# A perceiver block on one core: the first table of expert blocks computed later, two gathers issued earlier

## The chip, the core and the metric

One core of a Trainium2 chip runs the whole kernel as one program. A core has five engines with instruction streams of their own: the matrix engine (PE, with its weight loads shown apart as PEld), VectorE (DVE), ScalarE (ACT), GpSimd (POOL) and SyncE (SP). An engine works through its stream in order; streams meet only at semaphores. SP and POOL also issue the DMA transfers: SP the plain ones, POOL the gathers and scatters through a list of row numbers. The metric is device microseconds (us) of one execution, the median of several runs.

## The reference

Input x has 32 batches of 32 tokens of width 256; the context has 257 rows for each batch. Three residual steps follow each other, each on a layer norm (LN) of x:

```
x = x + cross_attention(LN(x), context, mask)      # 16 heads of 16
x = x + (1-dw) * Wo(rms_norm(att_0 - dw*att_1) v)  # self-attention in 32 tokens, 8 heads, two maps
n = LN(x)
p = softmax(n @ router.T); keep the best 2 of 8 experts, renormalise
x = x + sum_e p[e] * (down_e(silu(gate_e(n)) * up_e(n)))   # each with its bias
```

All arithmetic is in float32. The output is x, 1024 rows of 256.

## The kernel before

The 1024 tokens are 8 tiles (T = 8) of 128 rows, a tile is 4 batches. A loop runs over the tiles; in step t it does cross-attention for tile t, self-attention for tile t-1 (names `attend_...`) and the routing of tile t-2 (names `close_...`): x2, its norm xn2, the router's logits, the two chosen experts, the rank of each token within its expert. After the loop, `attend_...(T)` and `close_...(T)`, `close_...(T+1)` are left for the last two tiles. They are written out by hand, piece by piece, between the first expert blocks.

The expert part is a sparse one. SP stores xn2 of each tile to the DRAM tensor `expert_x`. POOL scatters an entry (token number, weight) for each token and each of its two experts into the list `slots` (line 593, two scatters for a tile). A block is 128 tokens of one expert; 23 blocks (NB) hold them all. Which expert a block has and where its row numbers start stands in `table`, which VectorE computes (`stage_table`, lines 1400 to 1416) from counts that PE adds up (line 839). That is done in three stages: `stage_table(0)` gives blocks 0 to 4, from the tokens of the tiles whose slots are stored by the end of the loop, `stage_table(1)` blocks 5 and 6, `stage_table(2)` the other 16.

Each block n takes this way:

- SP reads the table, loads the block's row numbers and weights (`ids`, line 408) and its two biases (line 416, 512 KB, spread over all partitions).
- POOL gathers 128 rows of `expert_x` (`gather(n)`, line 555) into one of two buffers; it waits for the ids and for the turn of block n-2.
- PE turns the rows (`block_rows`, line 847), ACT copies them (line 1135), PE multiplies by the gate and up weights (lines 863 and 872), VectorE adds the biases (lines 1424 and 1431), ACT applies silu, VectorE multiplies (line 1441), PE turns the product (line 882), ACT copies it, PE multiplies by the down weights (line 891), VectorE scales by the routing weight (line 1449).
- POOL adds the rows to the output in DRAM (`add(n)`, line 565); additions wait for each other.

The weights of all experts lie in SBUF by then. PE's stream is laid so that block n's turn stands behind block n+1's rows: gate n, up n, down n-1, rows n+1, turn n.

The order that matters here is each engine's own, as written after the loops. On VectorE `stage_table(0)` (line 1631) is first, then the inversion of the softmax sums, the copy `turn1` (line 1568), the parts of the last two tiles and `block_gate(0)`. On PE, `attend_project(T)` and a wait for the table are followed by the rows of block 0, the turns of xn1 and xn2 (line 922), the gate of block 0, and then the self-attention's matmuls `attend_qk` (line 974) and `attend_v` (line 981). Its scores (line 992) need a mask product of the queries, `q1_bd`: POOL makes one half (line 607), VectorE the other (line 1649). On POOL `close_rms` makes the factor for x2, `attend_rstd` and `close_rstd` the factors with which VectorE makes xn1 and xn2.

Of the kernel before, what the change touches and what calls it, by code (L numbers as in the profile page):

```python
# [15 lines left out]
B = 32  # L16
# [9 lines left out]
T = B * S // P  # L26
# [51 lines left out]
def perceiver_program(nc, x, ctxT, ctx_tailT, mask, wqT, wkT, wvT, columns, woT, bo,  # L78
# [3 lines left out]
    with ExitStack() as ctx:  # L82
# [399 lines left out]
        def _(pool):  # L482
# [66 lines left out]
            def gather(n):  # L549

                pool.wait_ge(ids_in[n % 3], 16 * (n // 3 + 1))
                if n >= 2:
                    pool.wait_ge(xgT_ps, n - 1)
                settle(pool)
                g.indirect_dma_start(  # L555
                    out=xg[n % 2], out_offset=None, in_=expert_x,
                    in_offset=bass.IndirectOffsetOnAxis(ap=ids_i[:, n, 0:1], axis=0)).then_inc(rows_in[n % 2], 16)

            def add(n):

                pool.wait_ge(y_ready, n + 1)
                if n >= 1:
                    pool.wait_ge(rows_added, 16 * n)
                settle(pool)
                g.indirect_dma_start(  # L565
                    out=out, out_offset=bass.IndirectOffsetOnAxis(ap=ids_i[:, n, 0:1], axis=0),
                    in_=y_rows[n % 2], in_offset=None, compute_op=ALU.add).then_inc(rows_added, 16)
# [9 lines left out]
            def close_rms(t):  # L577
                pool.wait_ge(ms_ready, t - 1)
                step(g.tensor_tensor(rms[:, :], ms[:, :], neg_half[:, 0:1], ALU.pow))
                settle(pool)  # L580
                g.tensor_scalar(rms[:, :], rms[:, :], one_m_dw[:, 0:1], None, ALU.mult).then_inc(rms_ready, 1)
# [15 lines left out]
            def attend_rstd(t):  # L597
                pool.wait_ge(var1_ready, t)
                settle(pool)
                step(g.tensor_scalar(rstd[:, :], mv[:, 1:2], LN_EPS, None, ALU.add))  # L600
                g.tensor_tensor(rstd[:, :], rstd[:, :], neg_half[:, 0:1], ALU.pow).then_inc(rstd1_ready, 1)

            def attend_queries(t, chunks):
                pool.wait_ge(qk1_evac, t)
                q4 = qk1[:, 0, :, :].rearrange("p c (b q) -> p c b q", b=BT)
                for c in range(chunks):
                    ins = g.tensor_tensor(  # L607
                        q1_bd[:, c, :, :, :],
                        q4[:, c, :, :].unsqueeze(2).to_broadcast([P, BT, HH, S]),
                        head_mask[:, :].unsqueeze(1).unsqueeze(3).to_broadcast([P, BT, HH, S]), ALU.mult)  # L610
                ins.then_inc(q1_bd_ready, 1)
# [41 lines left out]
            close_att(T)  # L653
            pool.wait_ge(pads_in, 32 * (1 + T - TA))
            pool.wait_ge(xn2_stored, 16 * TA)
            gather(0)
            close_rms(T)
            attend_rstd(T)
            close_rstd(T)
            gather(1)  # L660
            pool.wait_ge(y0_stored, 16 * TA)

            gather(2)
            attend_queries(T, 1)

            gather(3)
            close_att(T + 1)
# [5 lines left out]
            close_rstd(T + 1)  # L673
            add(1)

            add(2)

            close_slots(T + 1, last_slots_stored)
            pool.wait_ge(last_xn2_stored, 16)
            gather(5)  # L680
            add(3)
            gather(6)

            add(4)

# [12 lines left out]
        def _(pe):  # L698
# [345 lines left out]
            turn(T - 1, BT - 1, 1)  # L1044
            weigh(T - 1, BT - 1)
            attend_spread(T)
            close_weigh(T)
            close_project(T)
            attend_project(T)
            pe.wait_ge(table_ready, 1)  # L1050
            w = block_weights(0)
            block_rows(0)
            turn_rows(misc, xn1, xn1_ready, T, x1T_ps)
            turn_rows(place(T), xn2, xn2_ready, T - 1, x2T_ps)
            pe.wait_ge(experts_in, 48 * (E - LATE))
            pe.wait_ge(late_in, 48 * LATE)

            block_gate(0, w)
            close_route(T)
            attend_qk(T)  # L1060
            block_up(0, w)
            attend_v(T)
            block_rows(1)
            block_turn(0)
            attend_scores(T)
# [53 lines left out]
        def _(act):  # L1119
# [104 lines left out]

            turn0(B)
            close_o1(T, bank[2])
            block_rows(0)
            attend_x1T(T)
            close_x2T(T, bank[2])

            block_silu(0)
            attend_qk(T)
            close_lg_exp(T)
            attend_v(T)
            block_rows(1)
            block_turned(0)

# [24 lines left out]
        def _(dve):  # L1262
# [315 lines left out]
            def body(t, cross, attend, close):  # L1578
# [49 lines left out]
            tile_loop(dve, step, DVE_STEPS, body)  # L1628


            stage_table(0)
            invert_sums(B, 1)
            close_sums(T)
            turn1(B)
            close_turn(T)
            pick_heads(B, BT - 1)
            dve.wait_ge(o_evac, B)
            finish_weighing(T)
            close_ms(T, bank[2])
            attend_x1(T, x1b_last)  # L1640
            close_x2(T, bank[2], x1b)
            attend_xn1(T)
            close_xn2(T)

            block_gate(0)
            close_lg(T, bank[2])
            close_top(T)
            dve.wait_ge(qk1_evac, T)
            w.tensor_tensor(
                q1_bd[:, 1, :, :, :],  # L1650
                qk1[:, 0, 1, :].rearrange("p (b q) -> p b q", b=BT).unsqueeze(2).to_broadcast([P, BT, HH, S]),
                head_mask[:, :].unsqueeze(1).unsqueeze(3).to_broadcast([P, BT, HH, S]), ALU.mult
                ).then_inc(q1_bd_half_ready, 1)
            block_up(0)
            block_hidden(0)
            close_gates(T)
# [93 lines left out]
```

## Time and profile before

| | us |
|---|---|
| median of 3 runs (lowest, highest) | 518.05 (517.75, 520.04) |
| the profiled execution | 515.0 |
| its span from first to last instruction | 513.3 |
| PE busy | 463.7 (90%) |
| VectorE busy | 292.3 (57%) |
| ACT busy | 202.6 (39%) |
| POOL busy | 189.0 (37%) |

The busy times are sums over the span, in which engines overlap. The loop over the tiles fills the time up to about 313 us, the last tiles and the first blocks lie between 313 and 390, the other blocks after that. In rows that are in order of time, a number in brackets is the idle time of that engine just ahead of the instruction, and behind the arrow stands what ended it. A granted clock of 1.00 is 2.4 GHz, 0.50 is 1.2 GHz.

### The profile page before, as it was taken

What the parts mean: (1) busy time and instruction counts of PE and PEld (TensorE: products, weight loads), DVE (VectorE), ACT (ScalarE), POOL (GpSimd) and SP (SyncE); (2) the same over time, 40 slices, a digit from 0 to 9 for tenths busy, and PEclk for the clock granted to TensorE, in tenths of its full rate; (3) what the DMA queues carried; (4) which work ended last, traced back from release to release, by engine and by line L of the source; (5) the groups of instructions that cost most, each with busy time, mean ns of one, the idle gap of its engine ahead of it and who ended that gap; (6) DMA issues with size and microseconds to landing.
All of it is one profiled execution on the core that took longest, in us unless ns stands there. A gap on an engine that the chain in (4) does not pass through costs nothing.

```text
span 513.3 us, 11452 instructions
## 1 busy us (share of the span) xinstructions
PE 463.7 (90%) x3580; PEld 316.5 (62%) x3580; DVE 292.3 (57%) x1020; ACT 202.6 (39%) x567; POOL 189.0 (37%) x299
## 2 busy tenths in 40 slices
PE   7899999999999999999999993687967999999992
PEld 7467676776776775776776772354534555556651
DVE  5354445667667668668568568566673344344440
ACT  0255555555454554554554551143131222222220
POOL 5121143154154253253353343333341543343422
PEclk9799999999999999999999996589997999999997
DMA  8503604015405115115110121222434545555531
GB/s 266 186 23 103 230 22 161 26 34 122 73 31 160 35 32 163 30 45 153 27 51 10 41 66 37 93 65 70 82 72 102 134 126 124 125 131 126 123 73 20
DMA packets 37229, 46.10 MB, mean 90 GB/s; under 512 B 7896, under 2 KB 29408, under 8 KB 37200
## 3 DMA queue, kind: packets, MB, share of 16 engines
q1 hardware_dynamic: 31936, 39.55, 25.7%
q0 software_dynamic: 4928, 6.05, 7.8%
q8 instruction: 15, 0.25, 0.2%
q10 hardware_dynamic: 336, 0.14, 0.1%
q14 instruction: 14, 0.11, 0.1%
HBM read 39.78 MB, written 6.03 MB: 89 GB/s over the span
## 4 chain that ended last, share of the span: by engine, by line
PE 71%; DVE 9%; issue 8%; POOL 6%; DMA 2%; ACT 1%; POOLq 1%; DVEq 0%
PE bank L712 10%; PE bank L863 9%; PE bank L726 9%; PE bank L891 6%; PE bank L872 6%; PE bank L793 6%; PE bank L808 4%; PE bank L974 3%; PE bank L826 2%; PE bank L882 2%; DVE attT_bd L1463 2%; PE bank L769 2%; PE bank L964 2%; PE bank L914 2%; PE bank L992 2%
## 5 line engine op out<-in xcount | busy, mean ns | idle before, releaser
L1349 DVE CUSTOM_DVE_ANT_0 work<-bank,mask_add 128x257 f32<-128x257 f32 x128 | 49.7, 424 | 63.8 <-PE bank L793 63.4
L1209 ACT ACTIVATE work<-work,s_min 128x257 f32<-128x257 f32 x128 | 64.2, 504 | 37.9 <-DVE s_min L1349 37.9
L712 PE MATMUL bank<-arena,wk 128*128 128x256 f32 x256 | 64.1, 393 | 0.3 <-DMA arena<-in_ctxT 0.3
L565 POOL DMA_INDIRECT out<-work,ids x23 | 36.5, 1587 | 65.5 <-DVE work L1449 62.0
L726 PE MATMUL bank<-wv,arena 128*128 128x256 f32 x256 | 60.5, 379 | 0.0
L712 PEld LDWEIGHTS bank<-arena,wk 128*128 128x128 f32 x256 | 46.2, 190 | 10.6 <-issue 3.8
L726 PEld LDWEIGHTS bank<-wv,arena 128*128 128x128 f32 x256 | 48.6, 190 | 6.6
L863 PE MATMUL bank<-arena,work 128*128 x92 | 48.3, 650 | 2.1 <-issue 0.2
L1424 DVE TENSOR_TENSOR work<-bank,qT 128x512 f32<-128x512 f32 x23 | 15.9, 691 | 52.9 <-PE bank L863 52.9
L891 PE MATMUL bank<-arena,work 128*128 x184 | 43.6, 380 | 0.8 <-ACT work L1147 0.8
L891 PEld LDWEIGHTS bank<-arena,work 128*128 128x128 f32 x184 | 34.9, 190 | 15.1 <-issue 11.5
L544 POOL TENSOR_TENSOR spread<-same_query,p_inv 128x128 f32<-128x128 f32 x32 | 12.8, 400 | 85.0 <-DVE p_inv L1358 84.9
L872 PE MATMUL bank<-arena,work 128*128 x92 | 43.4, 594 | 0.0
L808 PE MATMUL bank<-ident,work 128*128 128x128 f32 x256 | 39.5, 278 | 0.0
L607 POOL TENSOR_TENSOR q_bd<-qk,head_mask 128x1024 f32<-128x1024 f32 x15 | 28.4, 1912 | 21.9 <-ACT qk L1176 21.9
L808 PEld LDWEIGHTS bank<-ident,work 128*128 128x128 f32 x256 | 30.0, 143 | 9.9 <-issue 7.5
L1142 ACT ACTIVATE work<-work 128x512 f32<-128x512 f32 x23 | 14.5, 630 | 50.0 <-DVE work L1424 50.0
L555 POOL DMA_INDIRECT work<-expert_x,ids x23 | 23.1, 1003 | 29.2 <-DMA ids<-slots 22.4
L1135 ACT COPY work<-bank 128x256 f32<-128x256 f32 x23 | 8.6, 373 | 60.1 <-PE bank L847 60.1
L593 POOL DMA_INDIRECT slots<-entry,slot_u x16 | 16.8, 1052 | 35.2 <-DVE chosen_sum L1534 32.2
L872 PEld LDWEIGHTS bank<-arena,work 128*128 128x128 f32 x92 | 17.2, 190 | 20.1 <-issue 20.1
L863 PEld LDWEIGHTS bank<-arena,work 128*128 128x128 f32 x92 | 17.0, 206 | 19.4 <-issue 19.3
(219 smaller groups left out, 821.3 us busy)
## 6 DMA issues: line engine op xcount, KB each, us to landing
qT<-expert_bias SPq DMA_DIRECT2D x23, 512.0 KB, 3.7
arena<-in_ctxT SPq DMA_DIRECT2D x32, 256.0 KB, 2.8
arena<-in_gate_w SPq DMA_DIRECT2D x8, 512.0 KB, 3.7
arena<-in_up_w SPq DMA_DIRECT2D x8, 512.0 KB, 5.6
arena<-in_down_w SPq DMA_DIRECT2D x8, 512.0 KB, 7.7
x_all<-in_x SPq DMA_DIRECT2D x2, 512.0 KB, 5.7
expert_x<-xn SPq DMA_DIRECT2D x8, 128.0 KB, 1.7
out<-y SPq DMA_DIRECT2D x8, 128.0 KB, 1.8
```

Source lines behind the costliest of these rows:

```text
L555: g.indirect_dma_start(out=xg[n % 2], out_offset=None, in_=expert_x, in_offset=bass.IndirectOffsetOnAxis(ap=ids_i[:, n, 0:1], axis=0)).the ...
L565: g.indirect_dma_start(out=out, out_offset=bass.IndirectOffsetOnAxis(ap=ids_i[:, n, 0:1], axis=0), in_=y_rows[n % 2], in_offset=None, comp ...
L607: ins = g.tensor_tensor(q1_bd[:, c, :, :, :], q4[:, c, :, :].unsqueeze(2).to_broadcast([P, BT, HH, S]), head_mask[:, :].unsqueeze(1).unsqu ...
L712: ins = mm(bank[0][:, oc * KM:(oc + 1) * KM], wk[:, c, oc * P:(oc + 1) * P], ctx_b[j][:, c, :], start=(c == 0), stop=(c == DC - 1))
L726: ins = mm(bank[1][:, kt * D:(kt + 1) * D], ctx_b[j][:, c, kt * P:(kt + 1) * P], wv[:, c, :], start=(c == 0), stop=(c == DC - 1))
L793: ins = mm(bank[2 + g % 2][at_s:at_s + 64, 0:K], q_bd[j][at_q:at_q + 32, c, :, :].rearrange("p h q -> p (h q)"), kT[i][at_q:at_q + 32, c, ...
L808: ins = nc.tensor.transpose(bank[4 + c][:, kt * 2 * P + g * P:kt * 2 * P + (g + 1) * P], p_exp[j % 2][:, 2 * c + g, kt * P:(kt + 1) * P], ...
L863: ins = mm(bank[0][:, :], xgT[:, c, :], arena[:, bass.ds(w + c * F, F)], start=(c == 0), stop=(c == DC - 1))
L872: ins = mm(bank[1][:, :], xgT[:, c, :], arena[:, bass.ds(w + (DC + c) * F, F)], start=(c == 0), stop=(c == DC - 1))
L891: ins = mm(bank[4][:, 0:D], hT[:, f, :], arena[:, bass.ds(w + 2 * DC * F + f * D, D)], start=(f == 0), stop=(f == FT - 1))
L1209: a.activation(p_exp[i][:, g, :], s_m[g][:, :], ACT.Exp, bias=s_min[:, g:g + 1], scale=-1.0, accum_out=p_sum[i][:, g:g + 1]).then_inc(exp_ ...
L1349: w.tensor_tensor_reduce(out=s_m[g][:, :], in0=bank[2 + g % 2][:, 0:K], in1=mask_add[:, :], scale=1.0, scalar=BIG, op0=ALU.add, op1=ALU.mi ...
```

## The change

Two edits together; no operation, tile or semaphore is added or taken away. The first moves `stage_table(0)` on VectorE behind `attend_x1(T)`, and with it sorts the other streams by the new order: on PE and ACT the self-attention's projections of tile T come ahead of block 0, on POOL `gather(0)` stands behind `attend_rstd(T)` and `close_rms(T)`, `attend_queries` goes ahead of `gather(2)`, and VectorE's mask product of the queries goes ahead of `close_xn2(T)`. The second puts `gather(5)` and `gather(6)` on POOL ahead of `add(2)` and the stores of the slots of tile T+1. SP's stream is the same.

```diff
@@ -653,15 +653,15 @@
             close_att(T)
             pool.wait_ge(pads_in, 32 * (1 + T - TA))
             pool.wait_ge(xn2_stored, 16 * TA)
+            attend_rstd(T)
+            close_rms(T)
             gather(0)
-            close_rms(T)
-            attend_rstd(T)
             close_rstd(T)
             gather(1)
             pool.wait_ge(y0_stored, 16 * TA)
 
+            attend_queries(T, 1)
             gather(2)
-            attend_queries(T, 1)
 
             gather(3)
             close_att(T + 1)
@@ -673,13 +673,13 @@
             close_rstd(T + 1)
             add(1)
 
-            add(2)
-
-            close_slots(T + 1, last_slots_stored)
             pool.wait_ge(last_xn2_stored, 16)
             gather(5)
+            gather(6)
+            add(2)
+
+            close_slots(T + 1, last_slots_stored)
             add(3)
-            gather(6)
 
             add(4)
 
@@ -1044,22 +1044,22 @@
             turn(T - 1, BT - 1, 1)
             weigh(T - 1, BT - 1)
             attend_spread(T)
+            attend_project(T)
             close_weigh(T)
             close_project(T)
-            attend_project(T)
+            turn_rows(misc, xn1, xn1_ready, T, x1T_ps)
+            attend_qk(T)
+            attend_v(T)
             pe.wait_ge(table_ready, 1)
             w = block_weights(0)
+            turn_rows(place(T), xn2, xn2_ready, T - 1, x2T_ps)
             block_rows(0)
-            turn_rows(misc, xn1, xn1_ready, T, x1T_ps)
-            turn_rows(place(T), xn2, xn2_ready, T - 1, x2T_ps)
             pe.wait_ge(experts_in, 48 * (E - LATE))
             pe.wait_ge(late_in, 48 * LATE)
 
             block_gate(0, w)
             close_route(T)
-            attend_qk(T)
             block_up(0, w)
-            attend_v(T)
             block_rows(1)
             block_turn(0)
             attend_scores(T)
@@ -1224,14 +1224,14 @@
 
             turn0(B)
             close_o1(T, bank[2])
+            attend_x1T(T)
+            attend_qk(T)
+            attend_v(T)
+            close_x2T(T, bank[2])
             block_rows(0)
-            attend_x1T(T)
-            close_x2T(T, bank[2])
 
             block_silu(0)
-            attend_qk(T)
             close_lg_exp(T)
-            attend_v(T)
             block_rows(1)
             block_turned(0)
 
@@ -1628,29 +1628,29 @@
             tile_loop(dve, step, DVE_STEPS, body)
 
 
-            stage_table(0)
             invert_sums(B, 1)
+            turn1(B)
             close_sums(T)
-            turn1(B)
-            close_turn(T)
             pick_heads(B, BT - 1)
             dve.wait_ge(o_evac, B)
             finish_weighing(T)
+            close_turn(T)
+            attend_x1(T, x1b_last)
+            stage_table(0)
+            attend_xn1(T)
             close_ms(T, bank[2])
-            attend_x1(T, x1b_last)
             close_x2(T, bank[2], x1b)
-            attend_xn1(T)
-            close_xn2(T)
-
-            block_gate(0)
-            close_lg(T, bank[2])
-            close_top(T)
             dve.wait_ge(qk1_evac, T)
             w.tensor_tensor(
                 q1_bd[:, 1, :, :, :],
                 qk1[:, 0, 1, :].rearrange("p (b q) -> p b q", b=BT).unsqueeze(2).to_broadcast([P, BT, HH, S]),
                 head_mask[:, :].unsqueeze(1).unsqueeze(3).to_broadcast([P, BT, HH, S]), ALU.mult
                 ).then_inc(q1_bd_half_ready, 1)
+            close_xn2(T)
+
+            block_gate(0)
+            close_lg(T, bank[2])
+            close_top(T)
             block_up(0)
             block_hidden(0)
             close_gates(T)
```

First place: VectorE after the loop. Before, the end of the first block table (`done`), and then the inversion of the softmax sums, the copy of line 1568 and the turn of the attention:

```order
L1416 TENSOR_TENSOR done<-done,early 128x8
L1358 RECIPROCAL p_inv<-p_sum 128x4
L1453 TENSOR_REDUCE p_sum<-s 128x16
L1454 RECIPROCAL p_inv<-p_sum 128x16
L1455 TENSOR_TENSOR p_fac<-p_inv,sign 128x16
L1568 COPY work<-bank 128x512
L1463 STREAM_TRANSPOSE attT_bd<-att 32x8x32 x4
L1574 TENSOR_SCALAR o_even<-bank,parity 128x64
```

Of the changed kernel, where the same table begins (line 1406, `count_i`), with the end of the weighing (`oT`) and the statistics of x1 ahead of it:

```order
L1368 TENSOR_TENSOR oT<-o_sum,bank 128x256
L1463 STREAM_TRANSPOSE attT_bd<-att 32x8x32 x4
L1548 TENSOR_TENSOR x<-bank,x_all 128x256
L1549 TENSOR_TENSOR x1b_last<-x,sbo_s 128x256
L1372 BN_STATS stats<-x 128x6
L1374 BN_AGGR mv<-stats 128x2
L1406 TENSOR_SCALAR count_i<-bank 128x8
L1407 TENSOR_SCALAR nblocks_i<-count_i 128x8
```

The 22 instructions of the table moved from the head of this part to behind x1's statistics.

Second place: POOL after the loop, around `gather(0)` (the first line 555); lines 600 and 601 are the factor for xn1, 579 and 581 the one for x2, 586 and 587 the one for xn2, line 607 the mask product of the queries:

```order
-L555 DMA work<-expert_x,ids 128x256
+L600 TENSOR_SCALAR rstd<-mv 128x1
+L601 TENSOR_TENSOR rstd<-rstd,neg_half 128x1
 L579 TENSOR_TENSOR rms<-ms,neg_half 128x1
 L581 TENSOR_SCALAR rms<-rms,one_m_dw 128x1
-L600 TENSOR_SCALAR rstd<-mv 128x1
-L601 TENSOR_TENSOR rstd<-rstd,neg_half 128x1
+L555 DMA work<-expert_x,ids 128x256
 L586 TENSOR_SCALAR rstd<-mv 128x1
 L587 TENSOR_TENSOR rstd<-rstd,neg_half 128x1
+L555 DMA work<-expert_x,ids 128x256
+L607 TENSOR_TENSOR q_bd<-qk,head_mask 128x1024
```

`gather(0)` moved behind two factors and stands right ahead of the third.

Third place: POOL around the third addition (line 565 is an addition, 555 a gather, 593 the scatter of slots):

```order
+L565 DMA out<-work,ids 1152x256
+L555 DMA work<-expert_x,ids 128x256 x2
+L565 DMA out<-work,ids 1152x256
+L593 DMA slots<-entry,slot_u 10112x2 x2
 L565 DMA out<-work,ids 1152x256 x2
-L593 DMA slots<-entry,slot_u 10112x2 x2
-L555 DMA work<-expert_x,ids 128x256
-L565 DMA out<-work,ids 1152x256
-L555 DMA work<-expert_x,ids 128x256
-L565 DMA out<-work,ids 1152x256
```

The two gathers moved from behind the scatter of slots to between the second and the third addition.

## Rows read from the trace of the kernel before

**Rows 1.** Order of time, matrix engine, 319 to 345 (start us, us, engine, line, idle before).

```profile
319.37 0.65 PE L826 MATMUL bank<-work,v_rows 128*32 128x64 f32 x16 [4.84 <-DVE work L1568]
...
319.96 1.98 PE L956 MATMUL bank<-spread,head_dims 128*64 128x256 f32 x8
...
326.95 2.05 PE L964 MATMUL bank<-wo,oT 128*128 128x256 f32 x4
...
334.20 2.97 PE L863 MATMUL bank<-arena,work 128*128 x4
...
344.49 0.66 PE L882 MATMUL bank<-ident,work 128*128 128x128 f32 x4 [2.29 <-DVE work L1441]
```

**Rows 2.** Stretches: length, PE busy, granted clock, DMA share, GB/s.

```profile
327.00:328.00 1.00, 1.00 (x4) 0.50 0.00 0
...
336.00:337.00 1.00, 1.00 (x3) 0.81 0.50 127
...
335.00:382.00 47.00, 40.08 (x184) 0.95 0.30 71
```

**Rows 3.** Order of time, VectorE, 313 to 344.

```profile
313.07 0.15 DVE L1406 TENSOR_SCALAR count_i<-bank 128x8 int32<-128x8 f32 x1
...
317.18 0.17 DVE L1416 TENSOR_TENSOR done<-done,early 128x8 f32<-128x8 f32 x1
...
318.54 0.68 DVE L1568 COPY work<-bank 128x512 f32<-128x512 f32 x1
...
323.05 0.42 DVE L1365 TENSOR_TENSOR o_sum<-bank,v_tail 128x256 f32<-128x256 f32 x1
...
332.05 0.38 DVE L1554 TENSOR_SCALAR xn<-x,mv,rstd 128x256 f32<-128x256 f32 x1
...
340.15 2.96 DVE L1649 TENSOR_TENSOR q_bd<-qk,head_mask 128x1024 f32<-128x1024 f32 x1
```

**Rows 4.** Waits of SP's queue, 310 to 400 (total us, times, longest us).

```profile
SPq L407 <- DMA slots<-entry,slot_u: 1.3, 1, 1.3
```

**Rows 5.** Order of time, SP's DMA queue.

```profile
319.31 0.36 SPq L408 DMA_DIRECT2D ids<-slots  x1
...
374.20 0.33 SPq L408 DMA_DIRECT2D ids<-slots  x1
...
388.39 0.33 SPq L408 DMA_DIRECT2D ids<-slots  x1
```

**Rows 6.** Order of time, POOL, 323 to 399.

```profile
323.62 1.20 POOL L555 DMA_INDIRECT work<-expert_x,ids  x1 [3.06 <-DMA ids<-slots]
...
332.60 0.57 POOL L587 TENSOR_TENSOR rstd<-rstd,neg_half 128x1 f32<-128x1 f32 x1
...
378.18 1.56 POOL L565 DMA_INDIRECT out<-work,ids  x1 [9.04 <-DVE work L1449]
...
382.63 0.98 POOL L555 DMA_INDIRECT work<-expert_x,ids  x1 [0.30 <-issue]
...
398.70 0.99 POOL L555 DMA_INDIRECT work<-expert_x,ids  x1 [0.31 <-issue]
```

**Rows 7.** Order of time, matrix engine, 387 to 404.

```profile
387.89 0.69 PE L847 MATMUL bank<-ident,work 128*128 128x128 f32 x2 [5.70 <-DMA work<-expert_x,ids]
...
396.23 1.98 PE L863 MATMUL bank<-arena,work 128*128 x4
...
401.49 0.39 PE L847 MATMUL bank<-ident,work 128*128 128x128 f32 x2
...
402.42 1.98 PE L863 MATMUL bank<-arena,work 128*128 x4
```

**Rows 8.** Order of time, VectorE, end of the third table.

```profile
386.13 0.17 DVE L1398 TENSOR_SCALAR table<-b_first 128x16 int32<-128x16 f32 x1
```

**Rows 9.** The issue of line 408 at 374.20, to its landing.

```profile
DMA to landing us min/median/max: 2.5/2.5/2.5
```

**Rows 10.** All 23 issues of line 555, to their landing.

```profile
DMA to landing us min/median/max: 2.7/2.8/5.8
```

More of the change, by code:

```diff
@@ L674, in _ @@
             add(1)
+            pool.wait_ge(last_xn2_stored, 16)
+            gather(5)
+            gather(6)
             add(2)
             close_slots(T + 1, last_slots_stored)
-            pool.wait_ge(last_xn2_stored, 16)
-            gather(5)
             add(3)
-            gather(6)
             add(4)
```

## The prediction

> **What bounds the kernel now.** I read the page's slices first: the matrix engine (PE) is busy nine tenths or more almost everywhere, except between about 310 and 400 us, where its share falls and the granted clock with it. The chain of waits agrees: inside the loop over tiles and inside the blocks after 390 it is nearly all matmuls, and between 313 and 390 it passes through POOL, VectorE and a gather. So I read only that stretch, in order of time, engine by engine. What the reader is to see in it are two holes.
>
> The first hole follows the loop. PE's second half of the weighing waits 4.84 us for the copy of line 1568 [rows 1], and that copy stands on VectorE behind the whole first block table, from 313.07 to 317.35, 4.3 us [rows 3]. All of the attention of the last tile is late by that, and PE works at half clock: 0.50 granted at 327 although the slice is wholly busy; it comes back in the slice from 336 [rows 2].
>
> The second hole is at 382. PE needs the rows of the sixth block (n = 5) and waits 5.70 us for their gather, until 387.89 [rows 7]. That gather left POOL only at 382.63, behind the third addition (378.18), which itself waited 9.04 us for VectorE, and behind two stores of slots [rows 6]. What comes after it starts at half clock. From 396.23 on a block takes 6.19 us, gate to gate (402.42 - 396.23) [rows 7], with PE always busy: a microsecond saved before that point is a microsecond off the end.
>
> **The second edit: gathers 5 and 6 ahead of the third addition.** Nothing is added; two gathers pass one addition and the two slot stores on POOL's queue, and what has to be known is when they can go.
> Gather 6 needs its row numbers: issued by SP at 374.20 [rows 5], landing 2.5 later [rows 9], so 376.7, and it can leave POOL at 376.9 and hold it for 0.98 [rows 6]. Gather 5, whose numbers are issued before those, goes before that. Both land between 2.7 and 5.8 after issue [rows 10]: gather 5, issued by 375.9 at the latest, is there by 381.7 in the worst case, before PE is free at 387.89 - 5.70 = 382.2. The wait is gone whole.
> The cost on POOL: it is free at 377.9, the addition begins at 378.18 [rows 6], so it moves by nothing, at worst by about 2.4, if the numbers of block 6 took as long as those of block 0 did (4.31, below).
>
> What is late next is VectorE, since its third table lay under PE's wait: it ends at 386.30 [rows 8], and the gate sum of block 5 stands behind it. Two paths lead to the gate matmul of block 6.
> By PE: rows of block 5 at 382.2, its gate 0.93 later (402.42 - 401.49) [rows 7], and a period of 6.19 after: 389.3.
> By VectorE: 386.3, then the gate sum, the up sum and the product, 512 columns each as the copy of line 1568 (0.68 [rows 3]), and the seed sum of 256 columns (0.42, as line 1365 [rows 3]): 388.8; then the turn, at full clock about 0.7 with its start: 389.5.
> Both say 389.4, against 396.23: a gain of 6.8. It includes the half clock after the wait, since PE no longer rests there.
>
> Then gather 7 must keep up. Before, it left at 398.70, behind the fifth addition, and with a flight of 2.7 [rows 10] reached PE at 401.4, when PE turned to it (401.49 [rows 7]): no slack at all. The addition ahead of it moves with PE, so the fit stays. But its row numbers were issued at 388.39 only [rows 5], after the slot stores, which this edit doesn't bring forward. They land 2.5 to 4.3 later, 390.9 to 392.7; gather 7 is wanted at 398.70 - 6.8 = 391.9. So between nothing and 0.8 is given back, more if the stores land later. I take 0.2: the second edit is worth 6.6.
>
> **The first edit: the table behind the chain.** The same VectorE instructions in another order; I lay their durations end to end from 313.07.
> The copy of line 1568 (0.68) with a reciprocal ahead ends at 313.9. The second half of the weighing follows by 315.0 (0.65 [rows 1], and the first half before it), the spread's matmuls 1.98 later [rows 1], 317.0. The three instructions that finish the weighing, 0.42 each [rows 3], end at 318.4, the projection (2.05 [rows 1]) at 320.5, and the statistics of x1, four instructions of at most 0.42, at 322.1. Now the table: 4.3, to 326.4, and only then xn1 (0.38 [rows 3]), 326.8. Before it ended at 332.43: 5.6 earlier. On ACT the moved copies keep the order in which PE makes their inputs, so I cost these moves at nothing; were one out of step it would be one copy of some 0.4.
>
> That is not the gain, since the first block is what PE now waits for. The table is ready about four short instructions (0.2 each) before its end, at 325.7. From there SP issues the first row numbers. Before, that was 319.31, with 1.3 of it a wait for slots [rows 4]; these landed long ago now, so I add 1.3, which is what was left of 319.31 minus the table: 327.0. Gather 0 began 323.62 - 319.31 = 4.31 after them [rows 5, 6]: 331.3, and POOL is held until 332.5 (1.20). The price of the new order lies here: the rstd of x2 stands behind that gather on POOL, and xn2 waits for it, then its store by SP. Two short instructions (0.57 for the second [rows 6], 0.9 with the first), 333.4; xn2, like xn1 some 0.4, 333.8; the turns of xn2 and of the gathered rows, two of 0.69 at half clock as in [rows 7], 335.2; the copy on ACT with its start, an estimate of 0.6 from a copy of that size on VectorE (0.42), 335.8. The gate matmul of block 0 begins there, not at 334.20 [rows 1]: 1.6 later.
> Against that, the mask product of line 1644 (1649 before), 2.96 on VectorE from 340.15 [rows 3], no longer stands between the gate of block 0 and its product; it fits into the wait for xn2. Should it take all of 2.96 there, from the end of the self-attention's first matmuls at some 332.4, it would end at 335.4, about when PE has the gathered rows; I cost it at nothing.
> So the turn of block 0, at 344.49 before [rows 1], comes at 344.49 - 2.9 + 1.6 = 343.2 if PE's gate still runs at half clock (2.97 [rows 1]), and about 1.0 sooner, 342.2, at full clock (1.98 [rows 7]). In the chain of waits scores, softmax and what follows up to 382 hang on it, so the gain is 1.3 or 2.3; I take 1.8. Bounds: with the longest flight of a gather, 5.8 in place of the median 2.8 [rows 10], the rows come at 337.1, some 2.3 after PE wants them, and the gain is -0.5; with row numbers as quick as block 6's (2.5) and full clock from 330 on it is 5.
>
> Which clock: in the slice from 327 PE was wholly busy and had 0.50 (1.2 GHz); after the dense work from 334.20 it rose within the slice from 336 [rows 2]. Dense work went without it once and brought it once, so I stay between. The Trainium skill ("TensorE: Matmul & The Clock Gate", Part 1: The HAM clock gate) says that sustained matmul work releases the throttle; by that the dense self-attention matmuls, now right ahead of the gate, bring 2.4 GHz to it and the first edit gives 2.3. The slice from 336 agrees with the page, the slice from 327 does not.
>
> **Sum.** The profiled execution took 515.0 us; 515.0 - 6.6 - 1.8 = 506.6. The median of the timed runs is 518.05, 3.05 above the profiled one; I take the gain of 8.4 off that: 509.6.
>
> **Rivals.**
> 1. Only the gathers pay. The first edit gives between +0.5 and -1.5, because block 0's rows come late and xn2 behind them on POOL. For it: two queues in series stand where the table had 1.3 of slack [rows 4]. Against it: 2.9 of VectorE work leaves the path in any case. Time: 518.05 - 6.6 + 0.5 = 512, up to 513.
> 2. The wait moves from gather 5 to gather 7. The slot stores land later than 388 because four transfers of POOL are now ahead of or beside them, and row numbers of block 7 at 391 to 392 let the gather go at 395. For it: no slack in [rows 7]. Against: the gathers that shared the transfer engines with these stores are gone from beside them. It costs 2 to 4: 512 to 514.
> 3. The change doesn't do what it says: the numbers of block 6 come so late that gather 6 holds up the addition, the stores and all that follows by as much as it brings. It needs a landing over 6 in place of 2.5 [rows 9]: 517 to 518.
> 4. Slower: the clock. PE now has more short pieces of work with waits between them from 313 to 335, and if it keeps 1.2 GHz not to 336 but through the staged blocks up to 382, every microsecond of matmuls there is doubled. Some 40 of the 47 us from 335 to 382 are matmuls, nearly all at full clock [rows 2], so it could cost over 20; it decides once about 8.4 us of work that ran at full clock runs at half, and at 11 the kernel is slower by 0.5%: 520.7. Against it: in the trace of before the dense work from 334.20 brought the clock back within some 2 us [rows 1, 2], and blocks 0 and 1 remain as dense.
>
> **Chances and range.** The forecast 0.62, with a range of its own from 507 to 511.5; rival 1 0.18; rival 2 0.09; rival 3 0.06; rival 4 0.05. From 506.5 to 514.0 the range takes in the forecast and rivals 1 and 2, and leaves out the last two and the best case of the first edit. A measurement of this kernel tells about 0.5% from no change, 2.6 us. Faster by more: the first three, 0.89. Within: 0.07. Slower: 0.04.
>
> **What would show it.** Right: PE's wait of 5.70 for the gathered rows of block 5 is missing, the gather of line 555 for it stands on POOL before the third addition, and VectorE goes from the third table into the gate sum with PE close behind; the gate of block 0 begins near 336, line 1644 takes less than 2.96, and the scores come one to two microseconds earlier; the blocks from the seventh on still take 6.19 each. Wrong: a new wait of PE ahead of the rows of block 7 or 0 of over 1.5 us, a granted clock of 0.50 beyond 340, or an addition of block 2 later than the gathers' own 2 us explain.

## The result, and the profile of the changed kernel

The changed kernel took 510.11 us in the median of 4 runs (506.75 to 511.36), the kernel before 517.94 beside it (517.75 to 520.04): a ratio of 0.985, with a 95% interval of 0.9808 to 0.9893. A second series gave 511.63 beside 517.43, 0.988 [0.9846, 0.9914]. The profiled execution took 509.32 with a span of 507.6; before it was 515.0 and 513.3. In the table of experiments below, the median and range of "both, gather 7 first" leave out its one slow run of six (516.78).

First the hole at 382. POOL in order of time (start us, us, engine, line; in brackets the idle time before and what ended it):

```profile
373.38 1.01 POOL L555 DMA_INDIRECT work<-expert_x,ids  x1 [4.49 <-issue]
377.67 0.96 POOL L555 DMA_INDIRECT work<-expert_x,ids  x1 [3.28 <-DVE work L1449]
378.94 1.62 POOL L565 DMA_INDIRECT out<-work,ids  x1 [0.30 <-issue]
...
382.16 0.96 POOL L593 DMA_INDIRECT slots<-entry,slot_u  x1 [0.30 <-issue]
...
390.22 1.57 POOL L565 DMA_INDIRECT out<-work,ids  x1 [4.74 <-DMA ids<-slots]
392.09 1.01 POOL L555 DMA_INDIRECT work<-expert_x,ids  x1 [0.30 <-issue]
```

Gathers 5 and 6 leave at 373.38 and 377.67, ahead of the third addition, which began at 378.18 before [rows 6] and begins at 378.94 now. On PE, against [rows 7]:

```profile
381.82 0.41 PE L847 MATMUL bank<-ident,work 128*128 128x128 f32 x2
...
389.21 1.98 PE L863 MATMUL bank<-arena,work 128*128 x4 [0.20 <-issue]
...
395.59 0.44 PE L847 MATMUL bank<-ident,work 128*128 128x128 f32 x2 [0.96 <-DMA work<-expert_x,ids]
...
396.58 1.98 PE L863 MATMUL bank<-arena,work 128*128 x4
...
402.76 1.55 PE L863 MATMUL bank<-arena,work 128*128 x3
```

The wait of 5.70 for the rows of block 5 is gone, and the gate of block 6 begins at 389.21 in place of 396.23. But the rows of block 7 now wait 0.96, so the next gate comes 7.37 later (396.58 - 389.21), and only the one after that the usual 6.18.

Now the hole behind the loop. PE, against [rows 1]:

```profile
314.02 1.08 PE L826 MATMUL bank<-work,v_rows 128*32 128x64 f32 x32 [2.27 <-ACT work L1155]
...
318.52 2.07 PE L964 MATMUL bank<-wo,oT 128*128 128x256 f32 x4 [1.51 <-DVE oT L1368]
...
334.28 0.63 PE L922 MATMUL bank<-ident,xn 128*128 128x128 f32 x2
334.92 0.69 PE L847 MATMUL bank<-ident,work 128*128 128x128 f32 x2
336.25 3.60 PE L863 MATMUL bank<-arena,work 128*128 x4 [0.65 <-ACT work L1135]
...
344.29 0.66 PE L882 MATMUL bank<-ident,work 128*128 128x128 f32 x4 [2.06 <-DVE work L1441]
```

The wait of 4.84 for the copy is gone and the projection runs 8.4 us earlier (318.52 against 326.95). Yet the gate of block 0 begins 2.05 later (336.25 against 334.20) and takes 3.60 in place of 2.97, and the turn of block 0 at 344.29 is just 0.20 ahead of the 344.49 of before. VectorE, against [rows 3]:

```profile
322.05 0.13 DVE L1406 TENSOR_SCALAR count_i<-bank 128x8 int32<-128x8 f32 x1
...
326.12 0.17 DVE L1416 TENSOR_TENSOR done<-done,early 128x8 f32<-128x8 f32 x1
326.33 0.41 DVE L1554 TENSOR_SCALAR xn<-x,mv,rstd 128x256 f32<-128x256 f32 x1
332.39 1.23 DVE L1644 TENSOR_TENSOR q_bd<-qk,head_mask 128x1024 f32<-128x1024 f32 x1 [3.14 <-ACT qk L1176]
```

And PE's granted clock (stretch: length, busy time of each engine, then the clock, DMA share, GB/s), against [rows 2]:

```profile
338.00:339.00 1.00, 1.00 (x3) 0.37 (x2) 0.00 (x0) 0.00 (x0) 0.00 (x0) 0.50 0.47 131
339.00:340.00 1.00, 1.00 (x6) 0.62 (x4) 0.12 (x1) 0.00 (x0) 0.00 (x0) 0.73 0.00 0
```

It comes back between 339 and 340, three slices later than before, so nearly the whole gate of block 0 ran at 1.2 GHz.

That holds for this execution. In the profile of the repeat, which is the same kernel, the gate of block 0 had the full clock and the low clock came one block later. PE, and its clock:

```profile
336.17 1.98 PE L863 MATMUL bank<-arena,work 128*128 x4 [0.65 <-ACT work L1135]
...
342.59 0.77 PE L882 MATMUL bank<-ident,work 128*128 128x128 f32 x4 [2.06 <-DVE work L1441]
...
346.19 3.62 PE L863 MATMUL bank<-arena,work 128*128 x4
```

```profile
348.00:349.00 1.00, 1.00 (x3) 0.48 (x2) 0.00 (x0) 0.98 (x2) 0.00 (x0) 0.50 0.00 0
```

From here on, places in different executions are counted from the last count of the loop's tiles on PE (line 839; at 310.29 in the kernel before, 310.44 in the changed one, 310.61 in its repeat). The turn of block 0 stands at 34.20, 33.85 and 31.98, the gate of block 3 at 56.99, 56.61 and 58.97. So the repeat gained 2.2 at the turn and was 2.0 behind three gates later. PE had waited 2.29, 2.06 and 2.06 ahead of that turn; behind it the clock stayed at 1.00 in the first two and fell to 0.50 in the third.

### The profile page after: what moved, and what is told of

The parts are those of the page before. It is cut to its first block, busy times and chain, and to the rows that moved or that the text cites. A ratio compares the mean times of both kernels' runs of the same rounds, so it can differ in the third digit from the quotient of the medians.

```text
span 507.6 us, 11453 instructions
## 1 busy us (share of the span) xinstructions
PE 466.1 (92%) x3580; PEld 317.4 (63%) x3580; DVE 290.4 (57%) x1020; ACT 202.6 (40%) x567; POOL 189.8 (37%) x299
## 4 chain that ended last, share of the span: by engine, by line
PE 69%; DVE 9%; issue 7%; DMA 5%; POOL 5%; ACT 1%; POOLq 1%; SPq 0%; DVEq 0%; ACTq 0%
PE bank L712 10%; PE bank L726 9%; PE bank L863 8%; PE bank L793 6%; PE bank L891 5%; PE bank L872 5%; PE bank L808 4%; PE bank L974 3%; PE bank L826 2%; PE bank L964 2%; PE bank L769 2%; PE bank L981 2%; PE bank L992 2%; DVE attT_bd L1463 2%; PE bank L882 2%
## 5 line engine op out<-in xcount | busy, mean ns | idle before, releaser
L793 PE MATMUL bank<-arena,q_bd 32*64 32x257 f32 x256 | 24.2, 400 | 4.7 <-ACT arena L1194 2.9
```

Source lines behind the costliest of these rows:

```text
L793: ins = mm(bank[2 + g % 2][at_s:at_s + 64, 0:K], q_bd[j][at_q:at_q + 32, c, :, :].rearrange("p h q -> p (h q)"), kT[i][at_q:at_q + 32, c, ...
```

## The experiments

Differences are read within a series, where the kernels share the runs of the kernel before. All ratios are to that kernel.

| kernel | median us (lowest to highest) | before | ratio, 95% interval |
|---|---|---|---|
| both edits again | 511.63 (510.15 to 512.38) | 517.43 | 0.988 [0.9846, 0.9914] |
| first edit alone | 516.31 (514.80 to 519.73) | 517.43 | 0.998 [0.9955, 1.0004] |
| second edit alone | 509.71 (508.57 to 511.74) | 517.43 | 0.9851 [0.9816, 0.9887] |
| both, gather 7 first | 512.38 (508.68 to 515.74) | 517.43 | 0.9888 [0.9835, 0.994] |
| both, gathers 7 and 8 first | 507.94 (505.89 to 509.48) | 517.23 | 0.9821 [0.9792, 0.9849] |
| second, gathers 7 and 8 first | 508.67 (507.54 to 509.85) | 517.23 | 0.9842 [0.9818, 0.9866] |
| both, matmuls of ones | 505.87 (504.05 to 506.90) | 517.23 | 0.9788 [0.9762, 0.9815] |
| both, 7 and 8 first, ones | 505.51 (504.04 to 506.63) | 517.23 | 0.9781 [0.9755, 0.9807] |
| before, ones | 512.01 (509.12 to 513.90) | 516.41 | 0.9916 [0.9891, 0.994] |
| first edit, ones | 512.22 (510.63 to 514.02) | 516.41 | 0.9921 [0.9896, 0.9945] |
| second edit, ones | 505.30 (503.10 to 506.54) | 516.41 | 0.9776 [0.9751, 0.9802] |
| both, ones, again | 505.97 (503.82 to 508.56) | 516.41 | 0.9794 [0.9764, 0.9823] |

### Each edit by itself

Both edits again, with no further edit.

> The changed kernel once more, as the common reference of this series. Both theories: 510.1 as before (506.8 to 511.4), PE's wait ahead of the rows of block 7 again about 1.0 us.

The first edit alone: POOL's order around the third addition is put back.

```diff
+            add(2)
+
+            close_slots(T + 1, last_slots_stored)
             pool.wait_ge(last_xn2_stored, 16)
             gather(5)
+            add(3)
             gather(6)
-            add(2)
-
-            close_slots(T + 1, last_slots_stored)
-            add(3)
```

> The first edit alone. Theory: in the profiles the turn of block 0 came only 0.2 us earlier (344.29 against 344.49), 0.34 when the later end of the loop is taken off, because the gate matmuls of block 0 still ran at half clock and took 3.60; so this kernel is 0.3 us faster than the one before, 517.6, at most 1.0. Rival: the profiled run of before was 3 us quicker than its timed runs, so the first edit pays the 1.8 us of the prediction or more where the clock comes back at another time: 516.1 or less.

The second edit alone is the kernel before with the reverse of these lines.

> The second edit alone. Theory: the wait of 5.70 us ahead of the rows of block 5 goes, the gate of block 6 comes 6.8 us earlier, and about 1.2 is given back at the rows of block 7: 517.9 - 5.6 = 512.3, and the rest of the 7.8 is the first edit's. Rival, the two only pay together: 514 or more.

Measured: the second edit alone gives the whole gain, 7.7 us (517.43 to 509.71); the first alone 1.1, with an interval that holds no change, and beside the second it adds 1.9 instead (509.71 to 511.63). With the first alone the wait for block 5 is as it was, only longer. POOL's gather 5, then PE:

```profile
380.66 0.97 POOL L555 DMA_INDIRECT work<-expert_x,ids  x1 [0.30 <-issue]
...
387.26 0.69 PE L847 MATMUL bank<-ident,work 128*128 128x128 f32 x2 [7.04 <-DMA work<-expert_x,ids]
388.59 3.68 PE L863 MATMUL bank<-arena,work 128*128 x4
```

In this profile (last count at 309.43) the turn of block 0 came 1.14 earlier than before and gather 5 left 1.11 earlier, at 71.23 in place of 72.34. But it took 6.6 to land in place of 5.2, and the gate of block 5 took 3.68 at half clock where it had taken 2.80. So what the first edit saved ahead of 382 was on the path, and was lost again there in this execution. With gather 5 early it saves nothing that shows either, and the reason for that had to be found.

### The new wait at block 7

Both edits, and gather 7 ahead of the fifth addition:

```diff
-            add(4)
-
             pool.wait_ge(last_xn2_stored, 32)
             gather(7)
+            add(4)
+
```

> The changed kernel with the gather of block 7 ahead of the fifth addition on POOL. Theory: gather 7 was late (392.09, PE waited 0.96 us) because it stood behind that addition, which waited until 390.2 for the landing of the one ahead; its row numbers had landed at 390.4. So it leaves at 390.7 to 391.0 and PE's wait falls to 0.2 or less: 0.8 us faster than the changed kernel. Rival: the row numbers, late by the slot stores, set it: the wait stays above 0.7 and the time is the same.

Measured: 512.38, no faster than the changed kernel (511.63). PE's wait at block 7 fell to 0.36, as expected, but in the profiled execution (515.14) the wait had moved by one block. The chain of waits (start us, us, what):

```profile
392.67 5.57 DMA out<-work,ids
...
399.54 1.42 issue
400.96 4.23 DMA work<-expert_x,ids
```

The fifth addition, now at 392.67, takes 5.57 to land; the sixth waits for that, and gather 8 stands behind the sixth. PE waits 4.22 for its rows and falls to half clock:

```profile
405.23 0.69 PE L847 MATMUL bank<-ident,work 128*128 128x128 f32 x2 [4.22 <-DMA work<-expert_x,ids]
406.56 3.67 PE L863 MATMUL bank<-arena,work 128*128 x4
```

So gather 8 has to move too. Both edits, or the second alone, with:

```diff
-            add(4)
-
             pool.wait_ge(last_xn2_stored, 32)
             gather(7)
-            pool.wait_ge(last_y0_stored, 32)
-            add(5)
+            add(4)
+
             gather(8)
+            pool.wait_ge(last_y0_stored, 32)
+            add(5)
```

> The changed kernel with gather 7 ahead of the fifth addition and gather 8 ahead of the sixth. Theory: with gather 7 alone moved, PE's wait went from rows 7 (0.36 in place of 1.0 to 1.5) to rows 8 (4.22), because gather 8 stood behind an addition that waited 4.83 for the landing of the one before; with both moved no wait ahead of rows 6 to 9 is over 0.5, and the kernel is 1.0 to 1.5 us faster than the changed one (511.6 in the last series): 510.3. Rival: the additions are late themselves, and the wait only moves on to a later block, by its y buffer or gather 9: a wait of over 2 us at blocks 8 to 10, time as the changed kernel or above.

> The second edit alone, with gathers 7 and 8 ahead of the additions as well. Theory that the first edit brings nothing: 509.7 - 1.3 = 508.4, level with or ahead of the run with both edits and these gathers. Rival, the first edit is worth 1 to 2: 1 to 2 us behind it.

Of the first of these, PE:

```profile
395.05 0.44 PE L847 MATMUL bank<-ident,work 128*128 128x128 f32 x2 [0.46 <-DMA work<-expert_x,ids]
```

The wait falls to 0.46, and in the other kernel to none. The time is 507.94 and 508.67, 3.7 and 1.0 under the same kernels without it in the series before (511.63 and 509.71). The waits that went were 1.47 and 1.35 in the profiles of those two; the second gain is within what the intervals leave open, and of the first more than half is not this wait. Here too the first edit makes no difference that can be told: 0.7.

### The clock, held by matmuls of ones

My theory for the missing first gain was now the half clock, which in the changed kernel lasted to 339. To test it, PE multiplies a matrix of ones by itself (41 times in all, and 57 times where the old order is kept) into parts of a bank that hold nothing at that time, in its waits from 311 to 355:

```diff
+            def keep_busy(n, to=bank[3]):
+                for _ in range(n):
+                    mm(to[:, 0:P], ones_sq[:, :], ones_sq[:, :], start=True, stop=True)
...
+            keep_busy(7)
             weigh(T - 1, BT - 1)
             attend_spread(T)
+            keep_busy(5)
             attend_project(T)
+            keep_busy(2)
             close_weigh(T)
```

and so on in the waits up to the seed product of block 1.

> The changed kernel with 41 matmuls of ones, 128 by 128, in PE's waits between 311 and 355, into banks that nobody reads; they compute nothing that is used. Theory: the first edit brings little because PE runs at half clock from 313 to 336 or 340, so the projections, the self-attention's matmuls and the gate of block 0 take twice as long; with the clock held at 1.00 the turn of block 0 comes some 3 us earlier after the loop's end (30.3 us after its count matmuls in place of 33.8) and the time falls by 3 to 4: 508. Rival: the row numbers and the gather of block 0 set it, then the turn comes at most 1 earlier and the time falls by 1 or less. If the added matmuls themselves stand in the way at half clock, it is slower.

> Both: the added matmuls of ones, and gathers 7 and 8 ahead of the additions. Theory: the two gains add: 511.6 - 3.5 - 1.3 = 507. Rival: as for the single ones.

Both are faster than without the matmuls of ones: 505.51 against 507.94 for the kernel with gathers 7 and 8 first, 2.4 within one series, and 505.87 against the 511.63 and 510.11 of other series. This looked like the theory. It was not yet shown, since the matmuls might do the same in the old order. So the four kernels with neither, either and both edits ran beside each other, all with such matmuls; in the old order they stand in that order's waits:

```diff
             turn(T - 1, BT - 1, 1)
-            weigh(T - 1, BT - 1)
+            keep_busy(7)
+            weigh(T - 1, BT - 1, 18)
             attend_spread(T)
+            keep_busy(2)
             close_weigh(T)
...
             block_rows(0)
+            keep_busy(11)
             turn_rows(misc, xn1, xn1_ready, T, x1T_ps)
```

(the 18 go between the two halves of that weighing).

> The kernel before, both edits left out, with matmuls of ones added where TensorE waits behind the loop (7 ahead of the weighing of the last batch, 18 between its two halves, 2 and 2 ahead of the other tile's two products, 11 ahead of the turn of xn1, 2 ahead of that of xn2, 7 ahead of the turn of block 0, 8 ahead of the seed product). They add nothing to the output. Base of the four kernels with such matmuls. Theory A (the half clock took the first edit's gain; only an order whose chain is short enough profits): the full clock shortens the spread product (1.98 to 1.08) and the two 2.07 products by 0.9 each and gate 0 from 2.97 to 1.98, some 3 us in all, 514 to 515. Theory B (the clock alone is worth 5 us in whatever order): 512 to 513.

> The first edit alone (table behind the chain of the last two tiles) with 41 matmuls of ones in TensorE's waits, as in the kernel with both edits. Theory A: 1.8 us and more under the kernel before with matmuls of ones, so 512 to 513, since gate 0 and its products then run early and at the full clock. Theory B: level with it within 0.7.

> The second edit alone with the matmuls of ones of the kernel before. Theory A: some 7 us under the kernel before with them and about 2 us above the kernel with both edits and them: 507.5 to 508.5. Theory B: level with the kernel with both edits and them, 505.5 to 506.3.

> Both edits with 41 matmuls of ones, the kernel that gave 505.87 in an earlier series, here beside the other three. Both theories: 505 to 506.5. What it is under the kernel with the second edit alone and matmuls of ones is what the first edit is worth with the clock held: 1.8 or more by theory A, under 0.7 by theory B.

My theory fell. The held clock is worth 4.4 us in the old order (516.41 to 512.01), and with it the first edit gives nothing: 512.01 to 512.22 without the second edit, 505.30 to 505.97 with it. The stretch from 313 to 339, of the second edit alone without and with the matmuls of ones:

```profile
313.00:339.00 26.00, 15.99 (x94) 10.40 (x84) 13.72 (x52) 3.69 (x7) 8.05 (x13) 0.61 0.18 62
```

```profile
313.00:339.00 26.00, 22.97 (x192) 18.36 (x192) 17.77 (x57) 6.51 (x13) 10.80 (x15) 1.00 0.20 62
```

In the kernel with both edits and ones it was 0.93 over the same stretch: 0.50 in the slices from 327 to 329, and 1.00 from 330 on. With the clock nearly out of the way the two orders can be laid side by side. The second edit alone, with ones (its line 868 is the gate, 887 the turn, 1661 the mask product); PE and VectorE:

```profile
330.44 1.91 PE L868 MATMUL bank<-arena,work 128*128 x4
...
339.67 0.66 PE L887 MATMUL bank<-ident,work 128*128 128x128 f32 x4 [0.72 <-DVE work L1453]
```

```profile
335.32 2.96 DVE L1661 TENSOR_TENSOR q_bd<-qk,head_mask 128x1024 f32<-128x1024 f32 x1
```

Both edits, with ones (line 851 turns the gathered rows, 867 is the gate, 886 the turn, 1658 the mask product):

```profile
333.35 0.44 PE L851 MATMUL bank<-ident,work 128*128 128x128 f32 x2 [0.63 <-DMA work<-expert_x,ids]
334.43 1.98 PE L867 MATMUL bank<-arena,work 128*128 x4 [0.65 <-ACT work L1149]
...
340.85 0.66 PE L886 MATMUL bank<-ident,work 128*128 128x128 f32 x4 [0.72 <-DVE work L1455]
```

and its chain of waits there:

```profile
328.13 5.17 DMA work<-expert_x,ids
...
334.43 1.99 PE bank L867 x4
```

Counted from the last count (at 309.37 and 310.57 in these two), the gate of block 0 begins at 21.07 in the old order and at 23.86 in the new, 2.79 later; the chain ahead of it runs through the gathered rows of block 0. From gate to turn it is 9.23 in the old order and 6.42 in the new, 2.81 less, since the mask product is out of the way. The turn stands at 30.30 and 30.28.

The kernel with both edits, gathers 7 and 8 first and ones had 1.00 over the whole stretch (last count at 309.60) and shows what the 2.8 is made of:

```profile
330.54 0.44 PE L926 MATMUL bank<-ident,xn 128*128 128x128 f32 x2 [0.87 <-DVE xn L1495]
332.32 0.44 PE L851 MATMUL bank<-ident,work 128*128 128x128 f32 x2 [1.34 <-DMA work<-expert_x,ids]
333.40 1.98 PE L867 MATMUL bank<-arena,work 128*128 x4 [0.65 <-ACT work L1149]
```

Its gate begins at 23.80, 2.73 later than in the old order, and its turn stands at 30.22. Of the 2.73, 0.14 is xn2's turn (line 926), later by that; 1.34 is PE's wait for the rows; 1.25 is the rows' turn and its copy, which now stand between xn2's turn and the gate. The edit takes one thing off the path and puts others of the same length on it.

## Why the prediction was right, and where it was not

The time of 509.6 and the sign came out: 510.11, 511.63 in the repeat. Of the two terms one carries it.

**The second edit, 6.6: right, by its own steps.** Gather 6 was to leave at 376.9 and left at 377.67: its row numbers, issued at 373.95, took 2.9 to land, and POOL began 0.82 after that, for which the forecast had 0.2. The addition behind it moved by 0.76; the bound of 2.4 for that does not come out of its own rows, which give 374.20 + 4.31 + 0.98 = 379.5, 1.3 behind 378.18. Gather 5 landed 3.5 after 373.38, far ahead of PE. The gate sum of block 5 on VectorE followed the third table at 385.96, with nothing between, as forecast. Counted from the last count, the gate of block 6 moved from 85.94 to 78.77, by 7.17, of which 0.35 was there at the turn of block 0: 6.8, the number of the prediction. The four pairs of kernels that differ by this edit alone give 7.7, 4.7, 6.7 and 6.25, 6.3 in the mean.

**The give-back at gather 7: right in kind, too small.** Taken at 0.2 with a bound of 0.8, it was 0.96, in the repeat 1.47 and with the second edit alone 1.35. The chain of the changed kernel shows the way:

```profile
382.16 5.84 DMA slots<-entry,slot_u
388.73 1.71 DMA ids<-slots
390.46 1.32 POOL out L565
392.09 3.46 DMA work<-expert_x,ids
396.58 1.98 PE bank L863 x4
```

The slots land 5.84 after their store, the row numbers follow at once and quicker than taken (1.71), and then the gather still stands behind an addition and takes 3.46 to land, not 2.7. It left 0.2 later than wanted (392.09 for 391.9); the other 0.8 of the 0.96 is the longer flight. With gathers 7 and 8 ahead of the additions 0.46 of the wait is left, or nothing. This is rival 2, under the lowest of its prices.

**The first edit, 1.8: wrong; it is worth nothing that can be measured.** The five pairs that differ by it alone give -1.1, +1.9, -0.7, +0.2 and +0.7 us (minus is faster), +0.2 in the mean. The chain up to the table came as laid out or sooner: xn1 began at 326.33 (326.4 forecast), the first row numbers left at 326.73 (327.0), gather 0 at 329.71 (331.3), and xn2 ended at 333.94 (333.8). The mask product did leave the path, at 1.23. What was mis-sized is the price, the gate of block 0, taken 1.6 later.

The step that failed is the flight of gather 0. I took the median of 2.8 from [rows 10] and kept 5.8 for the bound, so the rows were there before PE asked for them and the forecast has no wait. The flight was 5.2:

```profile
DMA to landing us min/median/max: 5.2/5.2/5.2
```

With the clock at 1.00 the two other parts of the price came out close to the forecast (xn2's turn 0.14 later, the rows' turn and copy 1.25; the forecast's 1.6 is 0.13 and 1.47), and the wait of 1.34 that it lacks is the whole 1.3 that it leaves as a gain without the clock. The median was the wrong row: it is over all 23 gathers, and gather 0 itself took 3.6 in the trace of before and 4.5 to 5.0 in the four other profiles of the old order. My bound of -0.5 for "the longest flight of a gather" was near what happened, and rival 1 (only the gathers pay) names the mechanism: block 0's rows come late.

Without matmuls of ones the clock decides what is seen. I took half of its gain, as if PE might have it back before the gate. In the profile of the changed kernel the rows just met xn2 (334.9 for both), the gate missed the forecast by 0.45 and took 3.60, longer than the 2.97 of before: 2.05 + 0.63 late against 2.96 off the path. In the repeat PE had the clock back, and the 2.2 at the turn is the forecast's own 2.3; but the gate of block 1 then took 3.62 in place of 1.88, and it was gone. So the assumption that what is won at the turn of block 0 is kept up to 382 failed too.

The time of 512 for rival 1 is as near to the repeat, 511.63, as the forecast was to the first series; the 1.5 us between the series are no more than the runs of one kernel lie apart (506.75 to 511.36).

**The clock.** Rival 4 did not come in the first profile: from 339 to 382 the mean granted clock was 0.95 in the changed kernel and 0.96 before. In the repeat it was 0.84, with 0.50 from 343 to 349, which is one of the signs of being wrong that the prediction names; the kernel before shows 0.50 beyond 340 as well, from 357 to 360. The low clock is not free in either order: the 4.4 us that the matmuls of ones bring in the old order are more than the 1.8 forecast for the first edit. In the second edit alone PE is busy 15.99 of the 26 us from 313 to 339 at a mean clock of 0.61, with ones 22.97 at 1.00. The Trainium skill ("TensorE: Matmul & The Clock Gate", Part 1: The HAM clock gate) says that sustained matmul work releases the throttle. These rows agree. In the changed kernel without ones PE was wholly busy in the slice from 338 to 339 and still had 0.50.

What is left open: why the first edit came out at -1.1 by itself and at +1.9 beside the second. The profiles of those kernels differ in the same sense, and in where the clock was low: the gate of block 4 comes 1.1 earlier with the first edit alone (62.71 against 63.83) and 1.0 later in the repeat than with the second edit alone (65.80 against 64.77). But one profile of each does not say how often each case comes, and the sum of both differences is within what the runs scatter.

**The base.** I took the gain off the median and carried over the 3.05 by which it lay above the profiled execution. Between the two profiled executions the gain is 5.7 (515.0 to 509.32): 6.8 and 0.35 less the 1.2 given back at block 7, which is 5.95; of the 0.25 that is missing, 0.15 lies ahead of the last count. Between the medians it is 7.8 in the first series and 5.8 in the repeat. That the first lies so near the 8.4 of the sum is in part luck, in the scatter of four runs: one of its two terms is worth nothing, and the repeat missed the sum by 2.6.

## What to carry to other kernels

When work is moved from the head of a chain to behind it, price the chain that hung on the moved work with the landing times of its own transfers, not with the median over a kernel: here 5.1 in place of 2.8 put a wait of 1.3 us where the forecast had none, and that was the gain. A gather that is ready but stands behind an addition which waits is worth moving, and then the next one in the queue has to be moved with it, or the wait only changes its block. Before a gain or a loss is put down to the clock, run both orders with the clock held, and take more than one profile: two executions of the same kernel had the low clock at different blocks. The matmuls of ones brought 4.4 us in the old order and 2.4 in the kernel with both edits and gathers 7 and 8 first. The fastest kernel, the second edit with them (505.30), does without the first edit.

## What the runs showed of the hardware

Gather 0 took 3.6 us to land in the kernel before, 5.2 in the changed one and 4.5 to 5.4 in the twelve other profiles, of either order. In the kernel before it was issued 0.88 behind the second of the two bias transfers of 512 KB (322.74), in the thirteen others 0.2 to 1.0 ahead of it (in the changed kernel 329.71 against 330.06). Whether that is the cause is not shown.

The mask products of VectorE and POOL, two operands of 1024 columns each, delay each other by whole instructions. Alone they took 1.23 (VectorE) and 1.92 (POOL). In the kernel before POOL began 0.03 ahead of VectorE, and VectorE's took 2.96 [rows 3]:

```profile
340.12 1.91 POOL L607 TENSOR_TENSOR q_bd<-qk,head_mask 128x1024 f32<-128x1024 f32 x1 [4.43 <-ACT qk L1176]
```

In the second edit alone VectorE began at 339.64 and POOL at 339.69:

```profile
339.64 1.23 DVE L1649 TENSOR_TENSOR q_bd<-qk,head_mask 128x1024 f32<-128x1024 f32 x1 [0.27 <-ACT qk L1176]
```

```profile
339.69 2.94 POOL L607 TENSOR_TENSOR q_bd<-qk,head_mask 128x1024 f32<-128x1024 f32 x1 [5.56 <-ACT qk L1176]
```

Who starts first takes its own time, the other nearly both (2.96 and 2.94 of 3.15). The Trainium skill ("SBUF — State Buffer", SBUF: two separate sides) says that the port pair which the two engines share is an exclusive lock for a whole instruction; these rows agree.
